# A graph, memory and expert kernel: exponentials in three pieces, alpha transposes amid the third expert, other PSUM banks for the inner rows, and a rearranged last token

**Profiler page.** The page is one execution under the profiler, slowest core; times in us unless marked ns, Lnnn a source line. Parts: engine busy times, 40 slices in busy tenths (PEclk is TensorE's granted clock), DMA queues, the critical chain, the costliest instruction groups (busy, mean ns, idle before and its releaser), DMA issues.

```text
span 4642.1 us, 61543 instructions
## 1 busy us (share of the span) xinstructions
PE 4199.4 (90%) x22568; PEld 1907.3 (41%) x22568; DVE 3448.4 (74%) x7239; ACT 2593.5 (56%) x3929; POOL 627.7 (14%) x746
## 2 busy tenths in 40 slices
PE   4988999999899999999999999999999999999988
PEld 1233443434344343344434434343444434444345
DVE  3678777778777778777778777787777778777762
ACT  2545556555565655556555565655556555565643
POOL 2201111011110201111011110201111011110100
PEclk8899999999999999999999999999999999999999
DMA  2000000000000000000000000000000000000000
GB/s 89 1 3 1 2 4 1 4 3 3 3 1 4 3 3 3 2 5 1 4 3 3 4 1 3 3 4 3 1 6 1 3 3 3 3 1 3 3 2 6
DMA packets 22811, 22.92 MB, mean 5 GB/s; under 512 B 3378, under 2 KB 21818, under 8 KB 22122
## 3 DMA queue, kind: packets, MB, share of 16 engines
q1 hardware_dynamic: 22506, 18.93, 1.3%
HBM read 14.72 MB, written 4.19 MB: 4 GB/s over the span
## 4 chain that ended last, share of the span: by engine, by line
PE 69%; DVE 16%; ACT 9%; issue 5%; POOL 1%; SPq 0%; DMA 0%; DVEq 0%; ACTq 0%; POOLq 0%
PE bank L881 12%; PE bank L834 9%; PE bank L951 8%; PE bank L942 8%; PE bank L718 5%; PE bank L851 3%; PE bank L792 3%; PE bank L872 2%; PE bank L837 2%; PE bank L781 2%; PE bank L730 2%; PE bank L868 2%; DVE X L1919 2%; PE bank L854 2%; DVE Ho L2068 2%
## 5 line engine op out<-in xcount | busy, mean ns | idle before, releaser
L1342 ACT ACTIVATE X<-bank,bgc 128x512 f32<-128x512 f32 (+1 forms) x624 | 418.9, 671 | 495.9 <-PE bank L881 424.4
L1919 DVE TENSOR_TENSOR X<-X,bank 128x1024 f32<-128x1024 f32 (+2 forms) x432 | 483.3, 1139 | 220.0 <-PE bank L762 111.6
L1296 ACT ACTIVATE X<-X,c_vec 128x1024 f32<-128x1024 f32 (+2 forms) x432 | 495.3, 1173 | 250.4 <-DVE X L1919 248.6
L942 PE MATMUL bank<-XT,c_w 128*128 128x512 f32 x1024 | 536.7, 638 | 88.6 <-ACT SQ L1378 80.2
L951 PEld LDWEIGHTS bank<-c_w,SQ 128*128 128x128 f32 x4096 | 488.1, 192 | 89.3 <-issue 70.0
L951 PE MATMUL bank<-c_w,SQ 128*128 128x128 f32 x4096 | 510.0, 277 | 0.0
L834 PE MATMUL bank<-R,c_W 64*128 64x512 f32 (+1 forms) x832 | 457.2, 630 | 32.2 <-ACT R L1326 30.0
L545 POOL TENSOR_TENSOR R<-X 128x512 f32<-128x512 f32 (+1 forms) x208 | 254.8, 1228 | 1601.6 <-PE bank L834 830.2
L881 PE MATMUL bank<-R,c_C 128*128 128x512 f32 (+1 forms) x832 | 455.5, 629 | 0.0
L868 PE MATMUL bank<-X,WR 64*128 64x512 f32 (+1 forms) x832 | 448.3, 624 | 0.0
L1378 ACT ACTIVATE SQ<-bank,c_vec 128x512 f32<-128x512 f32 x512 | 343.0, 686 | 155.6 <-PE bank L942 148.7
(11 more groups left out here) (269 smaller groups left out, 6692.5 us busy)
## 6 DMA issues: line engine op xcount, KB each, us to landing
c_w<-in_w SPq DMA_DIRECT2D x2, 2048.0 KB
out<-Ho SPq DMA_DIRECT2D x32, 128.0 KB, 1.9
c_fpW<-in_fpW SPq DMA_DIRECT2D x1, 3200.0 KB
X<-in_x SPq DMA_DIRECT2D x34, 75.0 KB, 2.0
X<-in_txt SPq DMA_DIRECT2D x32, 64.0 KB, 1.9
X<-in_sel SPq DMA_DIRECT2D x1, 600.0 KB
X<-in_sel SPq DMA_DIRECT2D x1, 300.0 KB
X<-in_raw SPq DMA_DIRECT2D x1, 256.0 KB
```

The costliest lines, as they stand in the source:

```text
L942: mm(hidden_bank(e, m), w1[:, k * P:k * P + P], XT2[:], start=True, stop=True).then_inc(hid_ps, 1)
L1296: A_(dst, dst, ACT.Gelu, bias=v(f"b{l}"), scale=v(f"g{l}")).then_inc(x_ok, 1)
L1342: A_(dst, bZ[k % 2][:, 0:cols], ACT.Identity, bias=bias).then_inc(zs_ok, 1)
L1919: TT(dst, dst, b, ALU.mult).then_inc(u_ok, 1)
```

**Timings so far.**

- median of 3 runs: 4637.22 us (4636.6 to 4638.68)
- the profiled execution's own time: 4643.92 us
- its span: 4642.1 us
- TensorE matmuls busy: 4199.4 us, 90% of the span
- VectorE, ScalarE, GpSimd busy: 74%, 56%, 14%
- TensorE's granted clock, mean: 0.968 of 2.4 GHz

**Reference program.**

```
for W, a_s, a_d, bg, R, g, b in layers:            # widths 3 -> 64 -> 128 -> 64, 4 heads
    h  = x @ W
    e  = leaky_relu(h.a_s at the source + h.a_d at the target, 0.2)   # edges: i-1, i, i+1
    w  = exp(e - max over the edges of a joint)
    x  = gelu(layer_norm(sum(w / sum(w) * h[source]) + bg + x @ R, g, b))
token = layer_norm(x.reshape(50 * 64) @ fpW + fpb)
h = concat(token, txt)                             # 256 tokens of a batch
q = l2norm(silu(causal_conv(silu(LN(h) @ wq1.T) @ wq2.T)))
h = h + (silu(q @ mem_w1.T) @ mem_w2.T) @ w_out.T
p = softmax(LN(h) @ router.T); top two, weights divided by their sum
h = h + sum over the two of weight * (gelu(LN(h) @ w1[e].T + b1[e]) @ w2[e].T + b2[e])
```

**Patch.** It does the following, in the steady steps unless said otherwise.

1. In layers 1 and 2 the subtraction of the maximum, and the Exp, are done in three pieces of 416 columns. VectorE's first sum waits for two pieces and its second for the third.
2. Layer 2's softmax: `down` of expert 2 comes ahead of `expert_bias`. TensorE transposes the alphas between the halves of `down` of expert 3, with no `keep_warm` ahead. VectorE does `add_bias` after `split_alphas` (before it, ahead of `alphas`), and adds expert 3 after `alphas_out`. Expert 3's hidden tiles lie in banks 3 and 4.
3. Expert 1 is gathered in bank 5 in place of 4 (its hidden tiles in 0 and 4), so the wait for its addition moves from turn 13 of layer 1's loop to just ahead of `gate_rows`. `up` waits for a free bank only from its third tile on, except for expert 7.
4. Layer 0's reciprocal of the next step, 416 columns after turn 3 of layer 2, becomes two halves after turns 2 and 5; the product with it moves from turn 6 to 8.
5. ScalarE loads the Gelu table in turn 13 of layer 1; before, after that layer's `variance_out`.
6. Window: `keep_warm(3)` is new at tiles 3 and 7; tiles 9 and 13 have 5 in place of 2. `keep_warm(2)` is new in turns 3 and 4, and the four of the last turn are gone. VectorE adds expert 5 after all products and `key_norms`, which uses bank 0 in place of 5. ScalarE does the first two hidden tiles of expert 7 ahead of the copy RT (L1435), not after it.
7. The last window: the memory network's steps are interleaved with expert 6 alone, expert 7 comes after them, and VectorE makes the norm of the new tokens ahead of adding experts 6 and 7. In the last `experts`, the wait for expert 1's addition stands ahead of `gate_rows`.

```
-            return (5, 4, 6, 7, 5, 5, 4, 3)[e]
+            return (5, 5, 6, 7, 5, 5, 4, 3)[e]
-            return bank[{1: (0, 5), 5: (6, 7)}.get(e, (1, 2))[m % 2]]
+            return bank[{1: (0, 4), 3: (3, 4), 5: (6, 7)}.get(e, (1, 2))[m % 2]]
...
-                    if k >= 2:
+                    if m >= 2 or e == 7:
                         pe.wait_ge(hid_sb, t * E * MT + k)
...
+                        if n in (3, 7):
+                            keep_warm(3, bank[0])
                         if n % 4 == 1 and n >= 5:
-                            keep_warm(2, bank[0])
+                            keep_warm(2 if n == 5 else 5, bank[0])
...
-                    if moe and m == PAIRS[0] + 1:
-                        keep_warm(4, bank[0])
+                    if moe and m in (3, 4):
+                        keep_warm(2, bank[0])
...
                     if m == 5 and tail:
-                        if moe:
-                            added(t - 1, 5)
                         key_norms(t)
                 if tail:
                     if not main:
                         if moe:
-                            added(t - 1, 5)
+                            up(t - 1, 6, (0, 1))
                         key_norms(t)
+                        if moe:
+                            up(t - 1, 6, (2, 3))
...
                     pe.wait_ge(kn_ok, t + 1)
+                    if moe:
+                        added(t - 1, 5)
...
-                if moe:
+                if moe and main:
                     up(t - 1, 6)
                     up(t - 1, 7, (0, 1))
                     down(t - 1, 6)
+                elif moe:
+                    down(t - 1, 6, (0, 1))
...
-                if moe:
+                if moe and main:
                     up(t - 1, 7, (2, 3))
+                elif moe:
+                    down(t - 1, 6, (2, 3))
...
+                if moe and not main:
+                    up(t - 1, 7)
...
                     if e == 2:
+                        added(t, 1)
                         gate_rows(t)
...
-                    if tail and m == 13:
-                        added(t, 1)
...
                 if tail:
+                    added(t, 1)
                     gate_rows(t)
                 score_columns(s, 2)
                 if tail:
                     up(t, 2)
-                    expert_bias(t)
                     up(t, 3, (0, 1))
                     pe.wait_ge(s_sb, s * 2 + 2)
                     down(t, 2)
+                    expert_bias(t)
                     up(t, 3, (2, 3))
-                    pe.wait_ge(f_ok, s * 2 + 2)
-                    down(t, 3)
-                alpha_parts(s, 2, 2 if tail else 30)
+                    pe.wait_ge(f_ok, s * 6 + 4)
+                    down(t, 3, (0, 1))
+                    hidden_done(t, 3)
+                alpha_parts(s, 2, 0 if tail else 30)
+                if tail:
+                    down(t, 3, (2, 3))
...
+                    for k in range(3):
+                        act.wait_ge(f_ok, s * 6 + 3 * (l - 1) + k + 1)
+                        A_(F[:, k, :], F[:, k, :], ACT.Exp).then_inc(exp_ok, 1)
...
+                    if l == 1 and n == 13 and chain:
+                        A_(carrier[:, 2:3], mhalf[:], ACT.Gelu)
...
+                if moe and main:
+                    hidden(t - 1, 7, (0, 1))
                 if tail:
                     act.wait_ge(rt_ps, t + 1)
                     A_(RT, bank[0][:], ACT.Copy, scale=0.5).then_inc(rt_sb, 1)
                 if moe:
-                    hidden(t - 1, 7)
+                    hidden(t - 1, 7, (2, 3) if main else range(MT))
...
+                    for k in range(3):
+                        TT(Fb[:, k, :], Fb[:, k, :], Mx[:], ALU.subtract).then_inc(f_ok, 1)
...
+                    if l:
+                        dve.wait_ge(f_ok, s * 6 + 3 * l)
+                        dve.wait_ge(exp_ok, s * 7 + 3 * l)
...
+                for half in (3, 4):
+                    if half in parts:
+                        x = Mx[:, (half - 3) * N4 // 2:(half - 2) * N4 // 2]
+                        link(nc.vector.reciprocal(x, x))
...
-                    if m == 1 and moe:
-                        add_expert(t - 1, 5)
...
+                    if m == PAIRS[0] - 1 and moe:
+                        add_expert(t - 1, 5)
...
                 if tail and not main:
                     attention_norm(t)
+                    if moe:
+                        add_expert(t - 1, 6)
+                        add_expert(t - 1, 7)
                     logits(t)
...
-                if moe:
-                    add_bias(t)
                 alphas(s, 2, Fb, Mx, Al)
                 split_alphas(s, 2)
                 if moe:
+                    add_bias(t)
                     add_expert(t, 2)
+                alphas_out(s, 2)
+                if moe:
                     add_expert(t, 3)
-                alphas_out(s, 2)
...
-                    if nxt and n in (3, 6):
-                        alphas(s + 1, 0, F0b, M0, Al0, (n // 3,))
+                    if nxt and n in (2, 5, 8):
+                        alphas(s + 1, 0, F0b, M0, Al0, ({2: 3, 5: 4, 8: 2}[n],))
```

More of the change, by code:

```diff
@@ L806, in alpha_parts @@
             def alpha_parts(s, l, warm):
-                pe.wait_ge(exp_ok, s * 3 + l + 1)
+                pe.wait_ge(exp_ok, s * 7 + 3 * l + 1)
                 keep_warm(warm, bank[1])
@@ L1085, in key_norms @@
                 for q in range(4):
-                    last = mm(bank[5][:, q:q + 1], QS[:, q * P:q * P + P], one[:], start=True, stop=True)
+                    last = mm(bank[0][:, q:q + 1], QS[:, q * P:q * P + P], one[:], start=True, stop=True)
                 last.then_inc(ss_ps, 1)
@@ L1216, in _ @@
                 iteration(STEPS - 1, True, True, False)
-                added(STEPS - 2, 7)
                 experts(STEPS - 1)
@@ L1260, in numerators @@
                     act.wait_ge(f0_ok, s + 1)
-                else:
-                    act.wait_ge(f_ok, s * 2 + l)
-                A_(F[:].rearrange("p k n -> p (k n)"), F[:].rearrange("p k n -> p (k n)"), ACT.Exp).then_inc(exp_ok, 1)
+                    A_(F[:].rearrange("p k n -> p (k n)"), F[:].rearrange("p k n -> p (k n)"), ACT.Exp)\
+                        .then_inc(exp_ok, 1)
+                else:
+                    for k in range(3):
+                        act.wait_ge(f_ok, s * 6 + 3 * (l - 1) + k + 1)
+                        A_(F[:, k, :], F[:, k, :], ACT.Exp).then_inc(exp_ok, 1)
             def pose_columns(s, b):
@@ L1422, in window @@
                     key_squares(t)
+                if moe and not main:
+                    hidden(t - 1, 6)
                 if main:
@@ L1990, in key_norms @@
                 dve.wait_ge(ss_ps, t + 1)
-                link(TS(rv[:], bank[5][:, 0:4], 4e-24, None, ALU.max))
+                link(TS(rv[:], bank[0][:, 0:4], 4e-24, None, ALU.max))
                 rsqrt(rs[:], rv[:], rt[:], nr_ok)
@@ L2117, in window @@
                     attention_out(t)
-                if main and tail:
                     attention_moments(t)
@@ L2121, in window @@
                     alphas_out(w, 1)
-                if moe:
+                if moe and main:
                     add_expert(t - 1, 7)
-                if tail and not main:
-                    attention_moments(t)
                 if tail:
```

10 lines of the change are left out of this document (7 added, 3 removed).

**Forecast.** TensorE's program, its waits and its lower-clock moments were taken as the bound. Window -76, layer 2's softmax -13, reciprocal -9, expert 1's bank -1, last token -15, start -3 summed to -117: 4520 us, range 4485 to 4546, 4568 with rival (a).

**Outcome.** The edit saved 2.8% of the run time.

The changed kernel takes 4506.5 us (median of 4 runs, 4500.5 to 4514.7) against 4636.9 (4 runs, 4631.9 to 4638.7): a ratio of 0.9722, 95% interval 0.9702 to 0.9742. The forecast was 4520; its own range went from 4485 to 4546, and rival (a) widened it to 4568. The profiled execution took 4501.7 us, with a span of 4499.9 (4642.1 before). This is where the 142.2 us came from. The last line of the projection (L1984, L1950 before) starts 16 times and cuts the span: up to the first one 8.0 us, the first step 2.7, the 14 steps after it 8.18 each (279.04 to 270.86), and from the last one to the end 17.0.

The account below looks back on a forecast made before the run.

Parts of the forecast that it names:

- rival (a): Low-clock stretches move instead of going, in the window's second and third stages and layer 2's softmax: 4573 us, chance 0.18.
- The window: Three stages of each window together save 6.0 us; fourteen windows give -84, less 10% for neighbours: -76 us.
- The third stage: Window: TensorE's 2.69 us wait for expert 7's first tile goes whole; 16.75 us at full clock, -3.9 on average.
- The second stage: Window, up to L1045: 21.1 us, -2.9 if the clock stays; counted as -1.9 because that was doubted.
- The first stage: Window: twelve more filler matmuls cost +0.9, the clock should hold: -0.2 us, between -0.8 and +0.9.
- Layer 2's softmax: Start of graph layer 2: pieces and new order bring its first difference 0.9 us earlier in 15 steps, -13.
- The reciprocal: Graph layer 2: first half stops TensorE for 0.9 us in place of 1.55, second for nothing; -0.6 in 15 steps, -9.
- The Gelu table: Layer 1, turn 13: nothing gained since VectorE's chain sets the end, nothing lost if covered; bounds 0 and +0.4 a step.
- The last token: Last window: expert 7 behind the memory network covers VectorE's norm, for which TensorE waited 5.40 us; -15, between -9 and -18.
- (b): VectorE becomes the bound in the window and starts layer 1 late by 1.5 us each time: 4541 us, chance 0.1.
- (c): Slower: first stage's filler pushes the tiles, clock stays low through layer 2's start; 4637 us and above, chance 0.02.
- (d): A table load also costs the drain, 1.3 us in turn 13 of layer 1, 15 times: 4540 us, chance 0.02.

Follow-up runs that it names:

- e1_order7: Changed kernel with ScalarE taking all four hidden tiles of expert 7 after the copy RT again: 4541.4 us, 0.9803.
- b1_order7: Kernel before the change with one edit alone, ScalarE taking expert 7's first two hidden tiles ahead of the copy RT: 4610.4 us, 0.9946.
- e3_fill2: Changed kernel with the second stage's filler as one block of four matmuls behind the last turn, not two each at turns 3 and 4: 4533.1 us, 0.9774.
- e4_fill12: Changed kernel with the second stage's filler in one block of four and the first stage's filler as before the change: 4543.2 us, 0.9800.
- e10_add5: Changed kernel with expert 5's addition back behind layer 0's second normalising turn on VectorE: 4517.4 us, 0.9743.
- e7_onepiece: Changed kernel with the exponentials of layers 1 and 2 in one piece again, one subtraction and one Exp: 4541.6 us, 0.9794.
- e6_recip: Changed kernel with layer 0's reciprocal again as one instruction after the fourth tile of layer 2: 4532.4 us, 0.9777.
- e9_layer2: Changed kernel with layer 2's softmax order put back as before, but expert_bias left behind down of expert 2: 4553.3 us, 0.9832.
- e8_last: Changed kernel with the last token's chain in the old order on three engines, including the wait for expert 7's addition: 4516.5 us, 0.9743.
- e11_recip_late: Changed kernel with the reciprocal's halves behind tiles 4 and 7 of layer 2 in place of 2 and 5: 4502.2 us, 0.9701.
- e12_all: Changed kernel with later reciprocal halves, no early Gelu load, and filler at the second stage's end, before expert 3's last tiles and layer 2's transposes: 4493.4 us, 0.9683.

**Why the prediction held, and where it was off.**

The likeliest case came, and the time is 13.5 us below it. By medians the change is worth -130.4 us for -117. By terms, in the profiled executions (-142.2, of which some 12 are how far these two lie from their medians):

**The window: -76 predicted, -95 measured** (14 x 6.81, from 68.69 to 61.88). The third stage is right: -3.9 predicted, -4.18 measured, 16.35 us at a full clock against 16.75. Its mechanism is shown by e1_order7 and b1_order7: the stop, and the low clock behind it. The fourth stage is +0.40 for my 0: the alphas are what is late next, as the text says, but they cost 0.6 us over the 6.4 of a window without that wait, not 0.3. The second stage is the term that was mis-sized: "I count -1.9", because I doubted that the clock would stay. It stayed in 11 of 14 windows and fell little in 3: 20.84 on average against the 21.1 that I had worked out for a full clock, -3.17 in all. (What I called "the full-clock row for the stage", 23.0 us, has a granted clock of 0.93 in the earlier trace rows; the 21.1 does not rest on it.) e3_fill2 and e4_fill12 show that the filler does this by where it lies, e10_add5 that 0.55 of it is the addition. The first stage is +0.14 for my -0.2. Its +0.9 for the filler was 1.06 (17.37 against the 16.3 us windows of e4_fill12). What I took for its return, the clock of this stage, comes back mostly in the next one. Last, the 10% (8 us) taken off "for what the neighbours of each step take back" had no row behind it. The fourth and the first stage did come out 0.40 and 0.34 us longer than I counted, 10 us in 14 windows, so the discount was near the mark by luck; the second stage, 1.27 us better than counted, or 18 us, outweighs both.

**The pieces: -0.95, measured 1.00 and 0.96** (e7_onepiece), with 0.55 us for an Exp piece in place of 0.5.

**Layer 2's softmax: -0.9 a step predicted, about -0.4 measured.** From the gate's transposes on, layer 2 lost 1.09 us a step, of which e6_recip gives 0.68 to the reciprocal. The mechanism came as described (waits of 1.10 and 1.51 us ahead, second half of expert 3 over the copies), but layer 2's first matmul comes 21.64 us after the gate's transposes, only 0.73 earlier (22.37 before), and its second tile follows the first by 1.67 us, not 1.29 (2685.68 to 2687.35; 2205.24 to 2206.53), so 0.4 go again. Since e7_onepiece gives 0.96 to the pieces alone, the order seems to win nothing and lose about 0.5: with the exponentials in one piece, layer 2's first matmul comes 22.62 us after the gate's transposes, later than before the change. That is worked out from differences and not shown, since e9_layer2 put a new wait in.

**The reciprocal: -0.6 predicted, -0.68 measured.** The first half stops TensorE for 0.81 us (12.1 us in 15 waits for L1922; 0.9 predicted), the second for nothing.

**The Gelu table: 0 and 0.** Both the bound (VectorE's chain) and the cover in turn 13 hold. Of the drain that the Trainium skill has in "ScalarE: Activation LUTs", section "What ACT_TABLE_LOAD costs", this trace shows none again: a load at 2536.78 lasts 1.28 us and the Exp runs from 2538.07; the row holds here, and not the page's figure. (By that drain, 1.3 us in 15 steps, the prediction's sum would have been about -97, not -99.)

**Layer 1: -0.1 predicted, -0.28 measured**, which is expert 1's bank or the gate rows' new place; it was not tried apart.

**The last token: -15 predicted, -17.0 measured**, shown by e8_last. `up` of the last experts was forecast 48.3 us after the projection (4557 - 4508.7) and came after 47.2; the wait for expert 1's addition is 1.22 (1.4 predicted).

**The start: -3 predicted, -8.0 and another -2.7 in the first step.** That can't be credited to the change, see the last section; the 3 us can't be told from that scatter.

Of the rivals, (a), the clock falling on, is what e3_fill2 looks like (+27 us), and it is there in small: in 4 windows of 14 in the third stage, and in 3 of 14 softmaxes of layer 2, where the clock was full in all steps before and is now 0.90. That last fall costs nothing: the stretch to L817 takes 17.9 us with it and without. (The time that the prediction gave for (a), 4573, lies outside its own range.) In (b) VectorE as the bound shows only as the 0.4 us of the fourth stage. (c) and (d) are out. Of the signs, the wait for the hidden tiles fell further than to the 30 us expected (16.6), and VectorE waits 0.18 us ahead of its first sum (5.9 us in 32), not 0.5. The prediction also had the clock fall "in the window only"; that held for the steps, but up to the first projection the clock was 0.88 on average.

**What to carry to other kernels.**

When a stop is removed, a second producer that was nearly as late takes part of it back: b1_order7 took 4.2 us out of one stage and had 1.6 back in the next, until the pieces made that producer earlier. So work out the cost of the two edits together. What filler matmuls are worth depended on where they lay: four in one block at the end of a stage lost 1.8 us of what two and two in the waits had won, and those of the first stage cost 0.3 us there and earned 0.9 in the next. When one part of an order is moved back for a test, move back what feeds it as well, or the test measures a new wait.

**What the runs showed of the hardware that I had not expected.**

The clock of a stage can change with an edit far away from it. e6_recip differs from the changed kernel only in a VectorE instruction of layer 2, and the third stage of the next windows, without any edit, falls to a granted clock of 0.91 in 11 of 14 windows in place of 4. e11_recip_late and e10_add5 show 8 and 6. In the window of e6_recip shown above it begins with the norms' matmuls, behind the short wait of 0.6 us: L1047 takes 2.07 us there, and 1.16 at a full clock. A third stage of over 16.9 us in these four kernels pays 0.6 to 1.7 us for its fall. e12_all, with two matmuls in that wait, has none beyond 16.75 us. Why the fall comes in one step and not in its neighbour with the same instructions, the runs do not say.

The start scatters by it too. The first projection's last line starts between 318.7 and 330.7 us in the profiled executions, and the first step takes 268.2 to 278.2 us, with no order by what was edited. The mean clock up to that line is 0.91 in e1_order7, where it comes first, and 0.86 in e8_last, where it comes last; b1_order7 and the kernel before, with the same instructions up to there, are 3.7 us apart. In the first step, graph layer 1 takes 120.3 us at a clock of 0.93 in e8_last and 113.9 at 0.99 in the changed kernel. The same stretch in the changed kernel, in e8_last, which was edited in its last window only, and in e12_all (windows, 120 to 140 us):

```profile
120.00:140.00 20.00, 19.55 (x74) 8.36 (x75) 14.52 (x25) 9.91 (x15) 6.29 (x5) 0.88 0.00 0
```

```profile
120.00:140.00 20.00, 18.38 (x53) 7.34 (x54) 8.77 (x17) 4.38 (x7) 5.02 (x4) 0.52 0.00 0
```

```profile
120.00:140.00 20.00, 18.58 (x54) 7.34 (x54) 8.57 (x17) 4.58 (x7) 5.02 (x4) 0.51 0.00 0
```

74 matmuls against 53 and 54 in 20 us, at a clock of 0.88, 0.52 and 0.51. So single executions differ by some 10 us through the clock at the start, as much as whole parts of this change are worth; the steps' columns tell such parts where the median does not.
